# Attention values in two column tiles, softmax denominators in four

**Profile.** One profiled execution on the slowest core, in us unless ns is written; L12 is line 12 of the kernel. 1 busy time (PEld: TensorE's weight loads), 2 busy tenths in 40 slices (PEclk: granted clock), 3 DMA queues, 4 the chain that ended last, 5 costly groups with the idle time before them and its releaser, 6 DMA issues.

```text
span 2232.0 us, 29592 instructions
## 1 busy us (share of the span) xinstructions
PE 2085.2 (93%) x10222; PEld 1425.8 (64%) x10223; DVE 1340.4 (60%) x2633; ACT 904.6 (41%) x1484; POOL 154.5 (7%) x219
## 2 busy tenths in 40 slices
PE   4679999999999999999999999999879999999898
PEld 2466666786666786665786666687654444444676
DVE  6757788766778766778776776865322222222467
ACT  3335655435555434556435556522112222222111
POOL 0000000000000000000000000004710000000454
PEclk9779999999999999999999999999999999999999
DMA  5152111134111034111035112149952222222586
GB/s 169 58 162 80 38 57 58 57 103 133 58 57 58 29 122 143 57 57 39 29 128 156 57 38 76 45 155 332 371 172 93 86 94 88 91 93 86 181 272 216
DMA packets 149573, 245.19 MB, mean 110 GB/s; under 512 B 19392, under 2 KB 69184, under 8 KB 147408
## 3 DMA queue, kind: packets, MB, share of 16 engines
q1 hardware_dynamic: 127472, 196.41, 26.8%
q0 software_dynamic: 10240, 33.56, 4.4%
q10 hardware_dynamic: 11744, 13.67, 1.8%
HBM read 155.45 MB, written 88.15 MB: 109 GB/s over the span
## 4 chain that ended last, share of the span: by engine, by line
PE 81%; DVE 11%; DMA 3%; issue 3%; ACT 2%; POOL 0%; SPq 0%; ACTq 0%; DVEq 0%; POOLq 0%
PE psV L856 21%; PE psS L1989 11%; PE psS L832 9%; PE psQ L879 7%; PE psS L979 6%; PE psT L2013 5%; PE psS L1932 5%; PE psV L979 2%; PE psV L852 2%; PE psV L1977 1%; DVE AO L1212 1%; PE psQ L935 1%; DMA xres<-x_rows 1%; PE psT L898 1%; DVE E L1202 1%
## 5 line engine op out<-in xcount | busy, mean ns | idle before, releaser
L856 PE MATMUL psV<-E,V 128*128 128x512 f32 (+3 forms) x1536 | 556.3, 496 | 0.0
L1202 DVE TENSOR_TENSOR E<-E,EB 128x1024 f32<-128x1024 f32 (+3 forms) x384 | 355.3, 954 | 109.2 <-ACT E L567 106.9
L567 ACT ACTIVATE E<-psS,negc 128x1024 f32<-128x1024 f32 (+1 forms) x320 | 323.5, 1022 | 190.1 <-PE psS L832 188.3
L856 PEld LDWEIGHTS psV<-E,V 128*128 128x128 f32 x1536 | 265.5, 191 | 181.6 <-issue 133.1
L1989 PE MATMUL psS<-wgu,xeT 128*128 x576 | 259.1, 593 | 0.0
L832 PE MATMUL psS<-QT,KT 64*128 64x512 f32 (+3 forms) x2304 | 255.4, 358 | 1.1 <-ACT E L567 0.9
L832 PEld LDWEIGHTS psS<-QT,KT 64*128 64x128 f32 x2304 | 185.0, 187 | 65.0 <-issue 31.5
L879 PE MATMUL psQ<-Wst,xnTh 128*128 128x256 f32 x896 | 188.0, 308 | 6.0 <-issue 5.2
L2147 DVE TENSOR_TENSOR lh<-psS,lh 128x256 f32<-128x256 f32 x72 | 30.6, 424 | 242.8 <-ACT lh L1884 242.8
L1989 PEld LDWEIGHTS psS<-wgu,xeT 128*128 128x128 f32 x576 | 103.9, 190 | 103.3 <-issue 103.3
L879 PEld LDWEIGHTS psQ<-Wst,xnTh 128*128 128x128 f32 x896 | 144.4, 194 | 30.7 <-issue 26.7
(11 more groups left out here) (317 smaller groups left out, 3331.8 us busy)
## 6 DMA issues: line engine op xcount, KB each, us to landing
EB<-bias_rows SPq DMA_DIRECT2D x32, 1024.0 KB, 6.1
sorted_rows<-zero SPq DMA_DIRECT2D x4, 4608.0 KB, 22.7
xe<-sorted_rows SPq DMA_DIRECT2D x72, 256.0 KB, 2.7
expert_rows<-yo SPq DMA_DIRECT2D x72, 256.0 KB, 2.0
Wst<-wq_parts SPq DMA_DIRECT2D x16, 1024.0 KB, 8.3
xtok<-in_x SPq DMA_DIRECT2D x8, 1024.0 KB, 9.0
xt<-in_x SPq DMA_DIRECT2D x32, 256.0 KB, 3.0
x_rows<-y SPq DMA_DIRECT2D x32, 256.0 KB, 2.0
```

Source lines behind the costliest of these rows:

```text
L567: act.activation(E[:, F % 4, :, 0:w], psS[F % 2][:, :, 0:w], ACT.Exp, bias=sb["negc"][:]).then_inc(e["exp_made"], 1)
L856: ins = pe.matmul(psV[:, h, q - 512 * c:q - 512 * c + w], V3[:, j, DH * (1 - h):DH * (3 - h)], E[:, F % 4, h, at:at + w], start=False, sto ...
L1202: ins = dve.tensor_tensor(E[:, F % 4, :, at:at + w], E[:, F % 4, :, at:at + w], EB[n % 2][:, :, q - P * j:q - P * j + w], ALU.mult)
```

**Old kernel.**

| what | value |
|---|---|
| median of 3 runs | 2235.68 us |
| profiled execution, its span | 2233.9 us, 2232.0 us |
| TensorE busy (matmul) | 2085.2 us, 93% |
| VectorE busy | 1340.4 us, 60% |
| ScalarE busy | 904.6 us, 41% |
| chain that ended last | TensorE 81%, VectorE 11%, DMA 3% |
| of that chain, line 856 (values) | 21% |

**Computes.**

```python
q = (xn @ Wq).reshape(b, n, HEADS, DIM_HEAD).transpose(0, 2, 1, 3)
kv = xn @ Wkv
k, v = (kv[..., :DIM_HEAD], kv[..., DIM_HEAD:])
k = jnp.concatenate([nk, k], axis=1)
v = jnp.concatenate([nv, v], axis=1)
...
sim = jnp.einsum('bhid,bjd->bhij', q, k) * SCALE
sim = sim + attn_bias
sim = jnp.where(causal, neg, sim)
attn = jax.nn.softmax(sim, axis=-1)
out = jnp.einsum('bhij,bjd->bhid', attn, v)
out = out.transpose(0, 2, 1, 3).reshape(b, n, HEADS * DIM_HEAD)
return ln(out @ Wout, g_out)
```

**Patch.**

`V3` holds 64 columns of values and 32 columns of ones per key block, in place of 192 columns. `values` makes for each key block two matmuls with 64 columns of weights, one for each head, into the lower and the upper half of the rows of one PSUM bank. A new function `sums` makes the denominators in another bank, by four matmuls with 32 columns of ones: head 0 or 1, and the even or the odd blocks of 64 queries, each over half the queries of the key block, each into 32 rows of its own. `sums` runs after `values`, for both fills of a step (after the first `values`, where a half of a pair is complete). The evictions and the reciprocal then work on 128 x 256 elements of denominators; ScalarE spreads the reciprocals over the rows and columns that `norm` needs, in eight copies of 32 x 256 (`rx`). The tables place the new steps.

```diff
-    v3 = place("V3", [P, NT, 3 * DH])
+    v3 = place("V3", [P, NT, DH + QD])
+    place("sel", [P, 6, P], F32R)
...
+    def blocks(ap, x):
+        return ap.rearrange("p (n x q) -> p n x q", x=2, q=DH)[:, :, x]
...
             def den(m):
...
-                act.activation(den_[0:DH, cols], psV[DH:P, 0], ACT.Copy)
-                act.activation(den_[DH:P, cols], psV[0:DH, 1], ACT.Copy).then_inc(e["den_made"], 1)
+                act.activation(dn[:, c], psV[:, 1, 0:256], ACT.Copy).then_inc(e["den_made"], 1)
...
+            def rx(m, h):
+                act.wait_ge(e["rr_made"], m + 1)
+                act.wait_ge(e["nrm_made"], m - 1 if m else 0)
...
+                for to in range(DH * h, DH * (h + 1), QD):
+                    for x in range(2):
+                        at = DH * h + QD * x
+                        ins = act.activation(blocks(rs0[to:to + QD, 512 * (m % 2):512 * (m % 2 + 1)], x),
+                                             rc[at:at + QD, m % 2].rearrange("p (n q) -> p n q", q=DH), ACT.Copy)
+                ins.then_inc(e["rx_made"], 1)
...
             def values(F):
...
-                for h in range(2):
-                    if f in (0, 3):
-                        c = f // 3
-                        pe.matmul(psV[:, h], sel[:, n % 2 * 2 + h], eT[:, 512 * c:512 * (c + 1)], start=True, stop=False,
-                                  skip_group_check=True)
-                    for j, c, at in FILLS[f]:
-                        q, w = span(j, c)
-                        ins = pe.matmul(psV[:, h, q - 512 * c:q - 512 * c + w], V3[:, j, DH * (1 - h):DH * (3 - h)],
-                                        E[:, F % 4, h, at:at + w], start=False, stop=(f + 1 in ENDS), skip_group_check=True)
+                if f in (0, 3):
+                    c = f // 3
+                    cols = eT[:, 512 * c:512 * (c + 1)]
+                    pe.matmul(psV[:, 0], sel[:, 3 * (n % 2)], cols, start=True, stop=False, skip_group_check=True)
+                for j, c, at in FILLS[f]:
+                    q, w = span(j, c)
+                    for h in range(2):
+                        pe.matmul(psV[DH * h:DH * (h + 1), 0, q - 512 * c:q - 512 * c + w], V3[:, j, 0:DH],
+                                  E[:, F % 4, h, at:at + w], start=False, stop=(f + 1 in ENDS), skip_group_check=True)
+
+            def sums(F):
+
+                n, f = divmod(F, NF)
+                if f in (0, 3):
+                    pe.wait_ge(e["den_made"], 2 * n + f // 3)
+                    cols = eT[:, 512 * (f // 3):512 * (f // 3 + 1)]
+                    for x in range(2):
+                        pe.matmul(psV[:, 1, 0:256].rearrange("p (n q) -> p n q", q=DH), sel[:, 3 * (n % 2) + 1 + x],
+                                  blocks(cols, x), start=(x == 0), stop=False, skip_group_check=True)
+                for j, c, at in FILLS[f]:
+                    q, w = span(j, c)
+                    to = (q - 512 * c) // 2
+                    for h in range(2):
+                        for x in range(2):
+                            rows = slice(DH * h + QD * x, DH * h + QD * (x + 1))
+                            ins = pe.matmul(psV[rows, 1, to:to + w // 2].rearrange("p (n q) -> p n q", q=DH), V3[:, j, DH:DH + QD],
+                                            blocks(E[:, F % 4, h, at:at + w], x), start=False, stop=(f + 1 in ENDS), skip_group_check=True)
                 ins.then_inc(e["pv_made"], 1)
...
                         if d or it:
                             values(F - 2)
+                            if F % NF == 4:
+                                sums(F - 2)
                         beside(table, it, "mid", steps)
                         if d or it:
                             values(F - 1)
+                            if F % NF != 4:
+                                sums(F - 2)
+                            sums(F - 1)
...
             def ev(n, c):
...
-                for h in range(2):
-                    rows = slice(DH * h, DH * (h + 1))
-                    ins = dve.tensor_copy(AO[rows, n % 8, 512 * c:512 * (c + 1)], psV[rows, h])
-                ins.then_inc(e["ev_made"], 1)
+                dve.tensor_copy(AO[:, n % 8, 512 * c:512 * (c + 1)], psV[:, 0]).then_inc(e["ev_made"], 1)
```

More of the change, by code:

```diff
@@ L28 @@
 HEAD = 40.0
+QD = 32
 LIFT = 24
@@ L102, in arena @@
     q = place("qn", [P, NT, 4 * DH])
-    v3 = place("V3", [P, NT, 3 * DH])
+    v3 = place("V3", [P, NT, DH + QD])
+    place("sel", [P, 6, P], F32R)
     place("eT", [P, S], F32R)
-    place("sel", [P, 4, P], F32R)
     place("gout", [P, D])
@@ L201 @@
 ACT_TAIL = {(0, "mid"): (("x1Tc", 6),), (0, "end"): (("x1Tc", 7),)}
-ACT_D = {(0, "end"): (("den", -1),), (1, "mid"): (("r0", -1),), (1, "end"): (("hi_o", 0),), (2, "mid"): (("den", 0),),
-         (2, "end"): (("hi_o", 1),), (3, "mid"): (("r0", 0),), (5, "end"): (("den", 1),), (6, "mid"): (("r0", 1),),
-         (7, "mid"): (("den", 2),), (8, "mid"): (("r0", 2),)}
+ACT_D = {(0, "end"): (("den", -1),), (1, "mid"): (("r0", -1),), (1, "end"): (("hi_o", 0),), (2, "mid"): (("den", 0), ("rx0", -1)),
+         (2, "end"): (("hi_o", 1),), (3, "pre"): (("rx1", -1),), (3, "mid"): (("r0", 0),), (4, "mid"): (("rx0", 0),), (5, "mid"): (("rx1", 0),),
+         (5, "end"): (("den", 1),), (6, "mid"): (("r0", 1),), (7, "mid"): (("den", 2), ("rx0", 1)), (8, "pre"): (("rx1", 1),),
+         (8, "mid"): (("r0", 2),), (9, "pre"): (("rx0", 2),), (9, "mid"): (("rx1", 2),)}
 ACT_Q = {(2, "end"): (("sq", 0), ("y", 0)), (4, "end"): (("sq", 1), ("y", 1)), (6, "end"): (("sq", 2), ("y", 2)),
@@ L211 @@
 DVE_TAIL = {(0, "pre"): (("nrm", 7),), (0, "end"): (("lgc", 6), ("lgc", 7))}
-DVE_D = {(0, "end"): (("ev", -1),), (1, "end"): (("lo_o", 0), ("rr", -1)), (2, "pre"): (("ev", 0),), (2, "end"): (("lo_o", 1),),
-         (3, "end"): (("norm", -1), ("rr", 0)), (4, "end"): (("norm", 0),), (5, "end"): (("ev", 1),), (6, "end"): (("rr", 1),),
-         (7, "pre"): (("ev", 2),), (7, "end"): (("norm", 1),), (8, "end"): (("rr", 2),), (9, "pre"): (("norm", 2),)}
+DVE_D = {(0, "end"): (("ev", -1),), (1, "end"): (("lo_o", 0), ("rr", -1)), (2, "pre"): (("ev", 0),),
+         (2, "end"): (("lo_o", 1),), (3, "end"): (("norm", -1), ("rr", 0)), (5, "end"): (("ev", 1), ("norm", 0)), (6, "end"): (("rr", 1),),
+         (7, "pre"): (("ev", 2),), (8, "mid"): (("norm", 1),), (8, "end"): (("rr", 2),), (9, "end"): (("norm", 2),)}
 DVE_Q = {(2, "end"): (("red", 0),), (3, "pre"): (("qn", 0),), (4, "end"): (("red", 1),), (5, "pre"): (("qn", 1),),
@@ L248, in beside @@
             steps[name](n)
-EVENTS = ("v_stage", "qn_stage", "ln_stage", "x_stage", "null_stage", "k_stage", "s_made", "exp_made", "p_made", "pv_made", "ev_made", "den_made", "r0_made", "rr_made", "nrm_made", "q_made", "sq_made", "qn_made", "tq_made", "qh_made", "ql_made",
+EVENTS = ("v_stage", "qn_stage", "ln_stage", "x_stage", "null_stage", "k_stage", "s_made", "exp_made", "p_made", "pv_made", "ev_made", "den_made", "r0_made", "rr_made", "rx_made", "nrm_made", "q_made", "sq_made", "qn_made", "tq_made", "qh_made", "ql_made",
           "xn_made",
@@ L271, in attention @@
     PROD = ((0, 0), (0, 1), (1, 0))
+    dn, rc = (den_[:, 512 * i:512 * (i + 1)].rearrange("p (c n) -> p c n", c=2) for i in range(2))
     sm, at = sb["small"], [0]
@@ L572, in den @@
                 act.wait_ge(e["rr_made"], m - 1 if m else 0)
-                cols = slice(512 * c, 512 * (c + 1))
-                act.activation(den_[0:DH, cols], psV[DH:P, 0], ACT.Copy)
-                act.activation(den_[DH:P, cols], psV[0:DH, 1], ACT.Copy).then_inc(e["den_made"], 1)
+                act.activation(dn[:, c], psV[:, 1, 0:256], ACT.Copy).then_inc(e["den_made"], 1)
             def r0(m):
-                cols = slice(512 * (m % 2), 512 * (m % 2 + 1))
                 act.wait_ge(e["den_made"], m + 1)
+                act.wait_ge(e["rx_made"], 2 * (m - 1) if m else 0)
+                ch.link(act.activation(rc[:, m % 2], dn[:, m % 2], ACT.Ln, scale=LIFT_D))
+                act.activation(rc[:, m % 2], rc[:, m % 2], ACT.Exp, scale=-1.0).then_inc(e["r0_made"], 1)
+            def rx(m, h):
+                act.wait_ge(e["rr_made"], m + 1)
                 act.wait_ge(e["nrm_made"], m - 1 if m else 0)
@@ L582, in r0 @@
                     act.wait_ge(s_gl, B)
-                ch.link(act.activation(rs0[:, cols], den_[:, cols], ACT.Ln, scale=LIFT_D))
-                act.activation(rs0[:, cols], rs0[:, cols], ACT.Exp, scale=-1.0).then_inc(e["r0_made"], 1)
+                for to in range(DH * h, DH * (h + 1), QD):
[4 more added lines that the diff above has]
+                ins.then_inc(e["rx_made"], 1)
             def sq(X):
@@ L676, in windows @@
                                  r0=lambda m: r0(2 * n0 + m) if n0 % 8 or m >= 0 else None,
+                                 rx0=lambda m: rx(2 * n0 + m, 0) if n0 % 8 or m >= 0 else None,
+                                 rx1=lambda m: rx(2 * n0 + m, 1) if n0 % 8 or m >= 0 else None,
```

(50 more changed lines are left out.)

**Estimate beforehand.** The prediction took TensorE to bound the attention (busy 1184.05 of 1234 us). With matmul time unchanged, 2235.7 + 76 for changes of shape - 12 for saved waits = 2300 us, range 2150 to 2350.

**After the run.** The edit cost 0.7% of the run time.

The changed kernel took 2249.99 us (median of 6 runs, 2246.94 to 2250.2), the kernel before 2234.68 us beside it: a ratio of 1.007, 95% interval 1.0055 to 1.0085. It is slower by 15 us (0.7%), where 65 were forecast.

A forecast was written before the change was run, and what follows sets the result against it.

The forecast's parts named there:

- ScalarE's small copies lie off the path: Attention: ScalarE's copies spreading the reciprocals, and VectorE's shorter evictions, were put off the critical path, adding no time.
- The sums run two at a time: TensorE's denominators: four half-width products were expected to overlap only two at a time, not four, taking 278 us.
- The forecast's other way: Strongest opposite case: four tiles of the sums at once, costing 139 us, end near 2160 us; faster overall had chance 0.38.
- The values run two at a time: TensorE's value matmuls in two 64-column tiles: two at a time, 556.3 / 2 = 278 us.
- The price of changing the array's shape: TensorE switching between tile shapes: some 400 added changes at 0.19 us each, 76 us in all.
- The waits ahead of the null key's start: Waits ahead of line 852 in the attention, 12.2 us, which the forecast said can be saved.
- The direction: Whole kernel: slower expected, 2300 us against 2235.7; chances 0.54 slower, 0.38 faster, 0.08 within 0.3%.
- Matmuls unchanged: TensorE's values and sums at 278 us each were to leave the matmul time of 556.3 us unchanged.

**Why the prediction was wrong.**

The main cause: the change saves TensorE about 50 us of work, and the copies that spread the reciprocals take all of it back. ScalarE makes eight copies of 32 x 256 for each half of a head pair (512 of 0.414 us, 211.9 us in all), four at a time ahead of exponentials for which TensorE's scores wait. With these eight replaced by one copy of 0.623 us (the rows not exchanged), the changed kernel took 2187.84 us in place of 2249.99: the rest of the change is worth -46 us against the 2234.0 us of the kernel before. With the copies added to the kernel before, at the changed kernel's places, it took 2293.0 us, +59. The two add up to 2234.0 - 46 + 59 = 2247, close to what was measured. Both hold the change's later scaling of the values, which makes the output projection wait 8 to 9 us in all in place of 1.4, so the closeness is luck in part.

- **"ScalarE's small copies lie off the path": this step failed.** The forecast put them at nothing because ScalarE had room in the mean (626.88 us busy of 1234 in the attention). But scores are issued two fills ahead into two PSUM buffers, so an exponential that stands behind 1.69 us of copies stops TensorE 1.67 us. Of the 62 us between the changed kernel and the one with the short copy, idle time makes 30 (179.7 against 149.4 us) and the clock the rest: TensorE's granted clock stood at 1.2 GHz in place of 2.4 for 175.4 us in all against 113.6, in 22 stretches of the attention against 5, each behind idle time, and half of that difference, 31 us, is lost work.
- **"The sums run two at a time": this failed too, in the other direction.** The sums are the softmax denominators, 32 columns of weights each. It was argued that the two instructions of an f32 product hold up the next tile's if matmuls start in program order. The trace shows four starting together, 16 of them in 1.00 us where 3.44 would be needed one by one; `sums` is busy for 165.1 us, not 278. The Trainium skill, TensorE: Matmul & The Clock Gate, Why this matters for your kernels, gives 2.38 times for three column tiles of 32; here four gave 3.4 times. In what order the second instructions of the products stand in the engine's queue no run shows. The forecast's other way, four at once with an end near 2160 us, was right about the sums; with the one short copy the kernel came within 28 us of it.
- **The values run two at a time, as forecast:** 8 matmuls took 1.87 us where 3.63 were needed; 305.9 us in all with the half clock, against 278 forecast.
- **The price of changing the array's shape was about right as a sum:** 400 changes at 0.19 us, 76 us, were forecast. The trace has 506 more than before. With the short copy and the sums of each fill right behind its values, which makes 220 more still, the kernel took 2209.59 us in place of 2187.84. These are 21.8 us, 0.10 for each change; TensorE's work at full clock grew by 37 us, 0.17 each, and less idle time and half clock gave 16 back. So the 506 cost some 50 to 84 us, an estimate. Sums in fours save 139 us of the forecast's 278, and less the upper figure that leaves 55, near the 50 us of work that the change saves.
- **The waits ahead of the null key's start** were to be saved, 12 us; they fell from 12.2 to 4.9.
- **The direction came out right for a wrong reason.** Matmuls unchanged and 76 us of changes of shape were forecast (less 12 us of a wait); matmuls and changes of shape together were a gain of 46 us, and a term that was put at nothing cost about 60. Two errors of opposite sign left +15 where +65 was forecast.
- **Another reason for the fall of the clock, that the narrow tiles bring it about, is not borne out.** With the same tiles and the short copy, half-clock time is 113.6 us, near the 107.1 us before; with full tiles and the copies it is 155.7.

Still open: with the last four copies of the first three windows of each batch put behind the exponential, the kernel took 2221.84 us, 34 us more than with the one short copy. The traces lay 24 of these on TensorE's idle time (173.8 against 149.4 us) and 8 on the clock. The idle time is spread over several waits, 7 us of it still for exponentials; which of the other copies cause them was not tried.

**What to carry to other kernels.**

Column tiles pay on f32 matmuls with 64 or 32 columns of weights (1.9 and 3.4 times here, with one change of shape in each), and each change of shape costs 0.10 to 0.17 us, so group the matmuls of one shape. Before giving an engine with room some more small work, look at what stands behind it in its queue: if it is what the busiest engine waits for next, the delay is paid in full (1.67 us of idle TensorE behind 1.69 us of copies), and here, in sum, about a second time through the clock. Put such work behind the awaited instruction, or make it one instruction instead of eight.

**What the runs showed of the hardware that was not expected.**

A 32 x 256 copy on ScalarE took 0.414 us; other functions on 128 x 256 took 0.409 and 0.418 in the same trace, so four times the rows cost nothing. One copy of 128 x 512 took 0.623 us, and eight small copies cost over five times as much. The rows of 128 x 256 (columns as in the groups of the page):

```profile
L585 ACT ACTIVATE den<-den 128x256 f32<-128x256 f32 x64 | 26.7, 418 | 2.0
...
L584 ACT ACTIVATE den<-den 128x256 f32<-128x256 f32 x64 | 26.2, 409 | 0.0
```

Each of the 22 stretches at 1.2 GHz in the changed kernel's attention after 190 us, 3.4 or 6.8 us long, follows 1.0 to 3.7 us of idle TensorE. In sum the idle time of the copies is then about half of their price: 30 us of idle and 31 us of lost clock in the comparison above. For a single wait this cannot be counted on. Of 28 idle stretches of 1 us and more 6 had no half clock behind them, with the one short copy 17 of 22, and with the copies added to the kernel before even one of 2.61 us had none. What decides between them no run here shows.
